# Gathered messages of a graph layer through three PSUM banks instead of two

## The chip, the cores and the metric

One NeuronCore of a Trainium2 chip runs the whole kernel. The metric is device time in microseconds, as the median of several executions; less is better. Besides those there is one profiled execution, whose trace the rows further down come from.

## The reference, cut to what matters

```python
def gnn(x, W, edge_row, edge_col, edge_val):       # 12500 nodes x 256, 200000 edges
    support = jnp.matmul(x, W)
    msgs = support[edge_col] * edge_val[:, None]
    return jax.ops.segment_sum(msgs, edge_row, num_segments=12500)

x = x + gnn(_layernorm(x), L0_gnn_W, src, dst, edge_weight)      # src: row summed into, sorted dst: row gathered
x = x + ffn(_layernorm(x)[None], ...)[0]           # top-1 mixture of 8 experts, 256 -> 1024 -> 256
```

The edges come sorted by `dst`, the row that is gathered; the sum goes by `src`, which is in random order.

## The kernel before, in words

The kernel has four parts, one after the other. First it sorts: the 200000 edges stand in 112 chunks (`CH`) of 14 x 128, and a pass over the chunks works out to which place in a DRAM table called `bounce` each edge's message goes, so that messages of one block of 128 target nodes lie together; beside it `support = layernorm(x) @ W` is computed and stored as two float32r halves, high and low, in `support_dram`. Second, the **message stage** gathers the messages of each chunk and scatters them to `bounce`. Third, `sum_buckets` fetches the table again, block by block, and sums it with weighted one-hot matmuls (line 1712). Last come the routing and the experts.

The change touches the message stage alone. Its loops run over chunks, four to a turn (`CU`, `turns`, lines 437 to 440: the first turn and the last are written out, the ones between are a hardware loop). Each engine has its program written out by hand, and only counted semaphores tie them. For a chunk `s`:

- SP (`windows`, lines 523 to 530) loads the 128 rows of `support_dram` from which all of the chunk's edges gather into `win[:, k]`, 256 KB; it has four such buffers and waits on `g_m` until PE is done with chunk `s - 4`.
- DVE builds in `select` (lines 1020 to 1037) the selection matrices for PE's permutation of the edges; in `place_messages` (line 1058) it makes the one-hot gather matrices `oht` (line 1066), four per chunk, in two sets; `fields` (line 1039) takes the permuted edge fields out of PSUM into `dstc`, into the tail of the message rows and into `put`, the target rows. `fields` waits until the scatters of four chunks before have landed (`g_sent[k]`, line 1042), since `msg` and `put` have four slots.
- PE (`messages`, lines 1687 to 1701) has a fixed order: `permute` of the next chunk (14 small matmuls, line 1658, PSUM bank 0), `gather` for q = 0, 1, 2, `spread` of the next chunk (16 matmuls, line 1669, banks 1 to 4), `gather` for q = 3. A gather `q` holds two **pairs**; a pair is two messages to a partition, four matmuls of 128x256 (line 1680), that fill one bank of 128x512. A chunk has eight pairs (`CW // 2`), which go to banks 5 and 6 in turn. Bank 7 is used by nothing in this stage.
- ACT (`evict`, lines 1413 to 1419) copies each pair from its bank into `msg` (line 1418) and counts `g_msg` up.
- POOL (`send_rows`, lines 686 to 694) sends after every second pair one indirect DMA: 128 rows of 4128 bytes from `msg` to `bounce`, at the rows in `put`; rows without an edge are out of bounds and dropped. That is four scatters a chunk.

`since(pe, g_msg, n)` (line 410) is a wait until `n` evictions are done; a count that is a number of zero or less is left out. Before a pair writes its bank, line 1677 waits for `s * 8 + pair - 1` evictions, that is for the eviction of the pair two before it.

Of the kernel before, what the change touches and what calls it, by code (L numbers as in the profile page):

```python
# [5 lines left out]
def bass_gnn_then_top1_ffn(  # L6
# [23 lines left out]
    ACT = mybir.ActivationFunctionType  # L30
# [3 lines left out]
    N, D = x.shape  # L34
# [33 lines left out]
    CW = PL * K4  # L68
# [42 lines left out]
    with ctx:  # L111
# [3 lines left out]
        def sem(name):  # L115
            return ctx.enter_context(nc.semaphore(name))
# [54 lines left out]
        def sb_in(stack, name, shape, dt=f32):  # L171
            return stack.enter_context(nc.sbuf_tensor(name, shape, dt))
# [74 lines left out]
        oht = sb_in(chunk, "oht", [P, 2, CW, P], f32r)  # L247
# [4 lines left out]
        def oh2(slot):  # L252

            return msg[:, 2 * BPL + slot // 2, slot % 2 * K4 * P:(slot % 2 + 1) * K4 * P].rearrange("p (k m) -> p k m", k=K4)
# [26 lines left out]
        ps = ctx.enter_context(nc.psum_tensor("ps", [P, 8, 512], f32))  # L281
# [63 lines left out]
        g_msg = sem("g_msg")  # L345
# [64 lines left out]
        def since(eng, semaphore, count):  # L410

            if isinstance(count, int) and count <= 0:
                return
            eng.wait_ge(semaphore, count)
# [20 lines left out]
        def turns(eng, n, body):  # L435

            body(0)
            with eng.Fori(1, n - 1) as it:
                body(it)
            body(n - 1)  # L440
# [879 lines left out]
        def _(act):  # L1320
# [91 lines left out]
            with act.If(is_local > 0):  # L1412
                def evict(it):
                    for k in range(CU):
                        s = it * CU + k
                        for pair in range(CW // 2):
                            act.wait_ge(g_m, s * (CW // 2) + pair + 1)
                            nc.scalar.activation(msg[:, k * PL + pair // 2, pair % 2 * 2 * D:(pair % 2 + 1) * 2 * D],  # L1418
                                                 ps[:, 5 + pair % 2, :], ACT.Copy).then_inc(g_msg, 1)
                turns(act, CITER, evict)  # L1420
            with act.Else():
                with act.Fori(0, TILES) as s:
# [105 lines left out]
        def _(pe):  # L1528

            pe.wait_ge(s_const, 31)  # L1530
            for c in range(TC):
# [5 lines left out]
                for n, table in enumerate((srcR, dstR, wR)):  # L1537
                    done = nc.tensor.transpose(ps[:, 1 + c % 2, n * P:(n + 1) * P], table[:, c, :], ident[:, :])
# [113 lines left out]
            with pe.If(is_local > 0):  # L1652
                def permute(s, r):
                    pe.wait_ge(g_sel, s + 1)

                    since(pe, g_fld, s)
                    for t in range(CT):
                        done = nc.tensor.matmul(ps[:, 0, 0:5 * CW].rearrange("p (n c) -> p n c", n=5), sel[:, r, t, :],  # L1658
                                                fld[:, r, :, t, :], start=t == 0, stop=t == CT - 1)
                    done.then_inc(g_perm, 1)  # L1660

                def spread(s, k):

                    pe.wait_ge(g_fld, s + 1)
                    for q in range(PL):
                        since(pe, g_oht, (s - 1) * PL + q + 1)
                        for i in range(K4):
                            c = q * K4 + i
                            done = nc.tensor.matmul(ps[:, 1 + q, i * P:(i + 1) * P], dstc[:, k, c:c + 1].to_broadcast([P, P]),  # L1669
                                                    ident_b[:, :], start=True, stop=True)  # L1670
                        done.then_inc(g_bc, 1)

                def gather(s, k, q):
                    pe.wait_ge(g_oht, s * PL + q + 1)
                    for pair in range(2 * q, 2 * q + 2):

                        since(pe, g_msg, s * (CW // 2) + pair - 1)
                        for i in range(2):
                            for part in range(2):
                                done = nc.tensor.matmul(ps[:, 5 + pair % 2, i * D:(i + 1) * D], oht[:, k % 2, pair * 2 + i, :],  # L1680
                                                        win[:, k, part * D:(part + 1) * D], start=part == 0, stop=part == 1)
                        done.then_inc(g_m, 1)

                permute(0, 0)
                spread(0, 0)

                def messages(it):
                    last = isinstance(it, int) and it == CITER - 1
                    for k in range(CU):
                        s = it * CU + k  # L1690
                        more = not (last and k == CU - 1)
                        if more:
                            permute(s + 1, (k + 1) % 2)
                        pe.wait_ge(g_win[k], it * 16 + 16)
                        gather(s, k, 0)
                        gather(s, k, 1)
                        gather(s, k, 2)
                        if more:
                            spread(s + 1, (k + 1) % CU)
                        gather(s, k, 3)  # L1700
                turns(pe, CITER, messages)

                def sum_buckets(it):
                    for i in range(BU):
                        b = it * BU + i

                        since(pe, h_xr, b - 1)
                        for j in range(BPL):
                            slot = i % 2 * BPL + j
                            pe.wait_ge(h_oh, b * BPL + j + 1)  # L1710
                            for k in range(K4):
                                done = nc.tensor.matmul(ps[:, i % 2, 0:D], oh2(slot)[:, k, :], msg[:, slot, k * D:(k + 1) * D],  # L1712
                                                        start=j == 0 and k == 0, stop=j == BPL - 1 and k == K4 - 1)
                            done.then_inc(h_y, 1)
                turns(pe, BITER, sum_buckets)
# [139 lines left out]
```

## Time and profile before

| | us |
|---|---|
| median of 3 executions | 2864.91 (2864.14 to 2866.78) |
| profiled execution, its own time | 2864.28 |
| its span in the trace | 2862.1 |
| message stage in the trace, first gather matmul to last scatter issued | 470.3 to 1181.8 |
| PE busy, of the span | 2591.4 (91%) |
| DVE / POOL / ACT busy | 2229.3 / 1394.2 / 1078.2 |

The span runs from the first instruction recorded to the last. PE's busy time is modelled from pipelined matmuls, so a share near 100% need not be PE at its peak; PEld is the weight load that overlaps it. A wait stands at the instruction that waited, with the engine and line that released it. The DMA share is the mean over the core's 16 DMA engines of the time that their packets took; packets overlap a little, so it can pass 1.

### The profile page before, as it was taken

How to read it: one execution, taken by the hardware profiler on the slowest of the kernel's cores; microseconds unless marked ns; L12 is line 12 of the kernel's file. 1: busy time of each engine (PE TensorE's matmuls, PEld its weight loads, DVE VectorE, ACT ScalarE, POOL GpSimd, SP SyncE). 2: the span in 40 equal slices, each digit the busy share in tenths (PEclk: the TensorE clock that was granted, in tenths of full speed). 3: DMA queues.
4: the chain of work that ended last, by engine and by line, in shares of the span. 5: the costliest groups of instructions: out<-in, count | busy, mean ns of one | idle time of the engine just before them, and what ended most of it. 6: DMA issues, size and time to landing. Idle time of an engine off the chain costs nothing.

```text
span 2862.1 us, 61675 instructions
## 1 busy us (share of the span) xinstructions
PE 2591.4 (91%) x18983; PEld 2305.8 (81%) x18984; DVE 2229.3 (78%) x6085; ACT 1078.2 (38%) x2261; POOL 1394.2 (49%) x1365
## 2 busy tenths in 40 slices
PE   2888887999999999799999999999996999999996
PEld 2677776888888888688888888888895878878885
DVE  7888887888888888588888988888554677766675
ACT  0454554666666666300000000000263544554453
POOL 1122223666666666655555555555276243332333
PEclk7899998999999999899999999999855999999998
DMA  4478786999999999998888887888743131220221
GB/s 123 173 267 306 269 319 256 355 359 356 359 357 356 354 362 356 344 373 293 266 267 265 268 264 263 269 262 268 243 165 109 44 113 47 75 79 27 79 76 40
DMA packets 277508, 674.24 MB, mean 236 GB/s; under 512 B 44619, under 2 KB 112860, under 8 KB 277327
## 3 DMA queue, kind: packets, MB, share of 16 engines
q0 software_dynamic: 145920, 469.77, 46.3%
q1 hardware_dynamic: 131407, 202.33, 20.6%
q8 instruction: 80, 1.31, 0.2%
q14 instruction: 101, 0.83, 0.1%
HBM read 351.44 MB, written 376.23 MB: 254 GB/s over the span
## 4 chain that ended last, share of the span: by engine, by line
PE 75%; ACT 9%; DVE 8%; issue 4%; DMA 2%; DVEq 1%; POOL 1%; SPq 0%; ACTq 0%; POOLq 0%
PE ps L1712 30%; PE ps L1680 14%; PE ps L1816 8%; PE ps L1803 6%; ACT msg L1418 5%; PE ps L1669 4%; PE ps L1596 3%; PE ps L1548 3%; PE ps L1765 2%; PE ps L1658 2%; PE ps L1749 1%; ACT h L1500 1%; DMA fin_rows<-buf 1%; ACT hT L1506 1%; PE ps L1639 1%
## 5 line engine op out<-in xcount | busy, mean ns | idle before, releaser
L1712 PE MATMUL ps<-msg 128*128 128x256 f32 x3920 | 848.6, 380 | 15.8 <-DVE msg L1103 15.8
L1712 PEld LDWEIGHTS ps<-msg 128*128 128x128 f32 x3920 | 746.3, 190 | 117.9 <-DVE msg L1103 16.0
L710 POOL DMA_INDIRECT msg<-bounce,take_ring x490 | 489.6, 999 | 356.9 <-issue 353.7
L692 POOL DMA_INDIRECT bounce<-msg,put x448 | 483.9, 1080 | 243.7 <-issue 124.4
L1680 PE MATMUL ps<-win,oht 128*128 128x256 f32 x3584 | 543.5, 294 | 48.5 <-ACT msg L1418 48.5
L1418 ACT ACTIVATE msg<-ps 128x512 f32<-128x512 f32 x896 | 487.4, 596 | 239.2 <-PE ps L1680 239.2
L1103 DVE TENSOR_SCALAR msg<-iota,codes,msg 128x128 f32<-128x128 f32 x1960 | 551.2, 355 | 18.0
L1680 PEld LDWEIGHTS ps<-win,oht 128*128 128x128 f32 x3584 | 458.3, 190 | 94.1 <-ACT msg L1418 85.8
L1066 DVE TENSOR_SCALAR oht<-ps,iota_p 128x512 fp32r<-128x512 f32 x448 | 305.4, 744 | 118.5 <-PE ps L1669 117.5
L1324 ACT ACTIVATE sd<-ve 128x7 f32<-128x7 f32 x28 | 6.0, 214 | 883.0 <-DVE ve L811 883.0
L1816 PE MATMUL ps<-w2p,hT 128*128 128x256 f32 x2304 | 297.3, 288 | 14.1 <-DVE hT L1277 13.9
L1816 PEld LDWEIGHTS ps<-w2p,hT 128*128 128x128 f32 x2304 | 285.3, 195 | 23.4 <-DVE hT L1277 21.3
L1803 PE MATMUL ps<-fxT,w1p 128*128 128x512 f32 x1152 | 272.9, 397 | 15.1 <-issue 11.4
L784 POOL DMA_INDIRECT out_dram<-res,fidx x128 | 141.3, 1104 | 293.4 <-DVE res L1301 234.0
L1803 PEld LDWEIGHTS ps<-fxT,w1p 128*128 128x128 f32 x1152 | 219.3, 192 | 61.9 <-issue 12.1
L673 POOL TENSOR_TENSOR sout<-swhole,sout 128x256 fp32r<-128x256 f32 x98 | 84.7, 865 | 359.9 <-ACT swhole L1356 359.9
L1500 ACT ACTIVATE h<-ps,b1s 128x512 f32<-128x512 f32 x192 | 133.0, 692 | 265.2 <-PE ps L1803 210.4
L1277 DVE TENSOR_TENSOR hT<-h,hT 128x512 fp32r<-128x512 f32 x192 | 128.2, 692 | 115.0 <-ACT hT L1506 112.4
L1099 DVE TENSOR_SCALAR codes<-msg,used 128x4 f32<-128x4 f32 x490 | 121.9, 249 | 63.5 <-DMA msg<-bounce,take_ring 38.8
L1506 ACT ACTIVATE hT<-ps,b1s 128x512 fp32r<-128x512 f32 x192 | 132.9, 692 | 0.0
L759 POOL DMA_INDIRECT buf<-xr,slots x98 | 96.0, 980 | 70.6 <-DVE slots L1222 45.6
L1548 PEld LDWEIGHTS ps<-ohb,from_h 128*128 128x128 f16 x1568 | 84.2, 102 | 55.0 <-issue 25.6
(225 smaller groups left out, 3215.8 us busy)
## 6 DMA issues: line engine op xcount, KB each, us to landing
bounce<-zero SPq DMA_DIRECT2D x13, 3612.0 KB, 15.2
win<-support_dram SPq DMA_DIRECT2D x112, 256.0 KB, 6.0
support_dram<-sout SPq DMA_DIRECT2D x14, 1792.0 KB, 13.7
buf<-zero SPq DMA_DIRECT2D x13, 1280.0 KB, 18.0
fin_rows<-buf SPq DMA_DIRECT2D x32, 520.0 KB, 3.7
xin<-in_x_dram SPq DMA_DIRECT2D x13, 896.0 KB, 6.1
xr<-in_x_dram SPq DMA_DIRECT2D x13, 896.0 KB, 19.3
out_dram<-xr SPq DMA_DIRECT2D x13, 896.0 KB
```

The costliest lines, as they stand in the source:

```text
L692: pool.indirect_dma_start(out=bounce, out_offset=bass.IndirectOffsetOnAxis(ap=put[:, k, r:r + 1], axis=0), in_=msg[:, k * PL + r, :], in_o ...
L710: pool.indirect_dma_start(out=msg[:, slot, :], out_offset=None, in_=bounce, in_offset=bass.IndirectOffsetOnAxis(ap=take_ring[:, i // GB, i ...
L1066: nc.vector.tensor_scalar(oht[:, k % 2, q * K4:(q + 1) * K4, :].rearrange("p c m -> p (c m)"), ps[:, 1 + q, :], iota_p[:, 0:1], None, ALU. ...
L1103: done = nc.vector.tensor_scalar(oh2(slot)[:, k, :], iota_1[:, :], codes[:, i % 2, j, k:k + 1], msg[:, slot, K4 * D + K4 + k:K4 * D + K4 + ...
L1418: nc.scalar.activation(msg[:, k * PL + pair // 2, pair % 2 * 2 * D:(pair % 2 + 1) * 2 * D], ps[:, 5 + pair % 2, :], ACT.Copy).then_inc(g_m ...
L1500: nc.scalar.activation(h32[:, f % 4, :], ps[:, HB[f % 4], :], ACT.Relu, bias=b1s[:, bass.ds(e, 1), f])
L1506: nc.scalar.activation(hT[:, 0, f, :], ps[:, HB[f % 4], :], ACT.Relu, bias=b1s[:, bass.ds(e, 1), f]).then_inc(f_hs, 1)
L1548: done = nc.tensor.matmul(ps[:, 0, 0:BLOCKS], from_h[:, :], ohb[:, r, t, :], start=t == 0, stop=t == CT - 1)
L1680: done = nc.tensor.matmul(ps[:, 5 + pair % 2, i * D:(i + 1) * D], oht[:, k % 2, pair * 2 + i, :], win[:, k, part * D:(part + 1) * D], star ...
L1712: done = nc.tensor.matmul(ps[:, i % 2, 0:D], oh2(slot)[:, k, :], msg[:, slot, k * D:(k + 1) * D], start=j == 0 and k == 0, stop=j == BPL - ...
L1803: last = nc.tensor.matmul(ps[:, HB[f % 4], :], w1p[e][:, a, k, f * P:(f + 1) * P], fxT[:, b, k, :], start=k == 0 and a + b == 0, stop=k == ...
L1816: last = nc.tensor.matmul(ps[:, 5 + i // 2, i % 2 * D:(i % 2 + 1) * D], hT[:, a, f, i * P:(i + 1) * P], w2p[e][:, b, f, :], start=f == 0 a ...
```

## The change

Pair `p` of a chunk goes to bank `5 + p % 3` instead of `5 + p % 2`, on PE and on ACT. The wait ahead of a pair is set to the last pair that used the bank: for pairs 3 to 7 the pair three before it. As 8 is not a multiple of 3, the last pairs of a chunk lie in banks 5 (pair 6) and 6 (pair 7), and the next chunk begins with bank 5 again: pair 0 waits for pair 6 of the chunk before, pair 1 for pair 7, both as before the change, and pair 2 for pair 5 (bank 7).

```diff
@@ evict, ACT @@
-                                                 ps[:, 5 + pair % 2, :], ACT.Copy).then_inc(g_msg, 1)
+                                                 ps[:, 5 + pair % 3, :], ACT.Copy).then_inc(g_msg, 1)
@@ gather, PE @@
-                        since(pe, g_msg, s * (CW // 2) + pair - 1)
+                        since(pe, g_msg, s * (CW // 2) + (pair - 2 if pair > 2 else (-1, 0, -2)[pair]))
                         for i in range(2):
                             for part in range(2):
-                                done = nc.tensor.matmul(ps[:, 5 + pair % 2, i * D:(i + 1) * D], oht[:, k % 2, pair * 2 + i, :],
+                                done = nc.tensor.matmul(ps[:, 5 + pair % 3, i * D:(i + 1) * D], oht[:, k % 2, pair * 2 + i, :],
                                                         win[:, k, part * D:(part + 1) * D], start=part == 0, stop=part == 1)
```

No instruction is added or taken away.

## Rows read from the trace of the kernel before

**Rows 1.** The page: the chain that ended last, by line.

```profile
PE ps L1712 30%; PE ps L1680 14%; PE ps L1816 8%; PE ps L1803 6%; ACT msg L1418 5%; PE ps L1669 4%; PE ps L1596 3%; PE ps L1548 3%; PE ps L1765 2%; PE ps L1658 2%; PE ps L1749 1%; ACT h L1500 1%; DMA fin_rows<-buf 1%; ACT hT L1506 1%; PE ps L1639 1%
```

**Rows 2.** That chain in order of time, one chunk: start us, us, what.

```profile
801.68 0.61 ACT msg L1418
...
802.33 0.75 PE ps L1680 x4
...
803.11 0.61 ACT msg L1418
...
803.76 1.23 PE ps L1680 x8
804.99 0.91 PE ps L1669 x16
805.90 1.00 PE ps L1680 x8
806.90 0.52 PE ps L1658 x14
```

**Rows 3.** Timeline, 800 to 814: start us, us, engine line op [idle before <-releaser].

```profile
802.33 1.02 PEld L1680 LDWEIGHTS ps<-win,oht 128*128 128x128 f32 x8 [0.41 <-ACT msg L1418]
...
803.11 1.09 ACT L1418 ACTIVATE msg<-ps 128x512 f32<-128x512 f32 x2 [0.34 <-PE ps L1680]
...
803.76 1.03 PEld L1680 LDWEIGHTS ps<-win,oht 128*128 128x128 f32 x8 [0.41 <-ACT msg L1418]
...
808.65 1.02 PEld L1680 LDWEIGHTS ps<-win,oht 128*128 128x128 f32 x8 [0.42 <-ACT msg L1418]
```

**Rows 4.** Waits, 470 to 1181: who waited <- for whom: us, times, longest.

```profile
PEld ps L1680 <- ACT msg L1418: 85.8, 208, 0.4
...
DVE oht L1066 <- PE ps L1669: 116.8, 110, 3.4
```

**Rows 5.** Timeline of POOL, 814 to 846: the scatters around a long wait.

```profile
814.74 0.96 POOL L692 DMA_INDIRECT bounce<-msg,put  x1 [0.79 <-ACT msg L1418]
816.28 1.46 POOL L692 DMA_INDIRECT bounce<-msg,put  x1 [0.58 <-issue]
820.25 0.96 POOL L692 DMA_INDIRECT bounce<-msg,put  x1 [2.52 <-ACT msg L1418]
...
830.07 0.97 POOL L692 DMA_INDIRECT bounce<-msg,put  x1 [0.30 <-issue]
831.34 0.96 POOL L692 DMA_INDIRECT bounce<-msg,put  x1 [0.30 <-issue]
```

**Rows 6.** Stretches: sum, engines busy, granted clock, DMA share, GB/s.

```profile
480.00:650.00 170.00, 158.48 (x1670) 145.38 (x1669) 141.12 (x323) 116.66 (x215) 115.47 (x107) 1.00 0.96 357
690.00:815.00 125.00, 116.87 (x1233) 107.10 (x1232) 103.67 (x239) 85.76 (x159) 85.86 (x80) 1.00 0.97 359
```

**Rows 7.** The same view: 12.66 us each, just after three of POOL's long waits.

```profile
662.00:674.66 12.66, 11.83 (x126) 10.83 (x126) 10.54 (x25) 8.70 (x16) 9.78 (x10) 1.00 0.97 369
828.00:840.66 12.66, 11.83 (x127) 10.85 (x126) 10.55 (x25) 8.71 (x17) 9.33 (x10) 1.00 1.00 384
993.00:1005.66 12.66, 11.83 (x126) 10.83 (x125) 10.53 (x25) 8.71 (x17) 9.50 (x9) 1.00 0.98 376
```

**Rows 8.** The same view: the start of the sums, and a fill of DRAM from SBUF.

```profile
1196.00:1226.00 30.00, 29.93 (x128) 26.01 (x129) 25.66 (x96) 0.00 (x0) 17.55 (x18) 0.92 1.05 392
108.00:124.00 16.00, 14.66 (x194) 12.61 (x192) 13.89 (x26) 8.59 (x32) 4.64 (x4) 1.00 1.03 405
```

**Rows 9.** The DMA view, 476 to 546, then 1000 to 1100: windows, size, median us to landing.

```profile
win<-support_dram SPq DMA_DIRECT2D x11, 256.0 KB, 3.9
...
win<-support_dram SPq DMA_DIRECT2D x16, 256.0 KB, 6.3
```

**Rows 10.** Stretches of 0.4 us about the time a window's packets begin to move.

```profile
802.00:802.40 0.40, 0.19 (x3) 0.07 (x1) 0.37 (x3) 0.40 (x2) 0.32 (x1) 1.00 0.91 227
802.40:802.80 0.40, 0.40 (x4) 0.40 (x4) 0.40 (x2) 0.37 (x1) 0.40 (x1) 1.00 0.91 222
802.80:803.20 0.40, 0.40 (x6) 0.40 (x5) 0.40 (x1) 0.09 (x1) 0.24 (x1) 1.00 0.86 257
```

## The prediction

> **What bounds the kernel now.** I read the chain that ended last first, to see what the touched lines are worth: the gather matmuls (L1680) hold 14% of the span and their eviction (L1418) 5% [rows 1]. So the eviction, on an engine busy 38% of the time, is on the path for some 5% of it, and only in the message stage. Then the same chain in order of time for one chunk [rows 2]. The reader is to see a turn that repeats every 6.33 us: permute 0.52, gathers, twice an eviction of 0.61 that PE has to sit out, then gathers, spread 0.91, gathers. The timeline says what the eviction costs PE [rows 3]: the weight loads stand idle for 0.41 us twice a chunk (802.33 and 803.76; 808.65 is the next chunk's first), always on ACT. The list of waits gives the total, 85.8 us in 208 waits [rows 4]; 112 chunks have 224, so some records are missing, and 224 x 0.41 = 92 us. Last I read the stretches, because a stage can have a second limit under its first. There it is: through the stage the DMA engines are 0.96 to 0.97 busy and move 357 to 359 GB/s [rows 6].
>
> **The banks, step by step.** A pair costs PE 0.51 us (eight weight loads in 1.02) [rows 3]. From a pair's first matmul to the next use of its bank at distance two go 1.43 us: pair 2 starts at 802.33, its eviction at 803.11, and pair 4 starts at 803.76 [rows 3]. At distance two PE has only 1.02 us of other work, and 0.41 is missing. At distance three it has 1.53 us, 0.10 more than is needed, so the waits of pairs 3, 4 and 5 go. ACT takes 1.09 us for two evictions, 0.545 each, against PE's 0.51 for a pair; over six pairs in a row it falls behind by at most 5 x 0.035 = 0.18 us, but the bank of pair 5 is needed back only after the evictions of pairs 0 to 2, where the lag is 0.07. Pairs 6 and 7 have the spread (0.91) before them. Pairs 0 and 1 keep distance two; what hides their eviction is the permute of 0.52, which makes 1.54 us against 1.43. If that cover failed by 0.1, it would cost 0.1 us a chunk, on PE alone. PE's own turn is then 6.33 - 0.82 = 5.51 us. Nothing moves to another queue and no DMA is added.
>
> **What is late next.** ACT needs 8 x 0.545 = 4.4 us a chunk. DVE is busy 103.67 of 125 us, 5.25 a chunk, and waits for PE's spread now [rows 4, 6]; it would follow down to that. POOL spaces its scatters by 1.27 us when nothing holds it (830.07 to 831.34) [rows 5], and one in a chunk takes 1.46 instead of 0.96, so 4 x 1.27 + 0.5 = 5.6 us. These three let the stage come to 5.5 or 5.6.
>
> The DMA engines do not. A chunk moves 359 GB/s x 6.33 us = 2.27 MB, which the change leaves alone. What they can do at most, the stage shows by itself. Several times POOL stands still for 2.5 us and then sends at 1.27 us spacing until it has caught up [rows 5]; in those stretches the queue of scatters is always full, while PE and the window loads go on as ever. Three such stretches moved 369, 384 and 376 GB/s at shares of 0.97, 1.00 and 0.98 [rows 7]. That is the nearest row: same packets, same neighbours. Upper bounds from farther off are 392 GB/s (reads of the same table beside loads of x) and 405 (plain fills) [rows 8]; the lower bound is the 357 to 359 of now. I take the mean of the three, 376: 2.27 MB / 376 = 6.04 us a chunk, 0.29 less than now. The ends are 6.33 (nothing) and 2.27 / 405 = 5.61.
>
> Of PE's 0.82 us a chunk, then, 0.29 becomes time and 0.53 turns into a new wait. It goes back by `fields` on DVE, which waits for the scatters of four chunks before; queued behind it on DVE are `select` and the next `oht`, and PE's spread and permute wait for those. POOL's long waits cost nothing more as long as scatters stand in the queue.
>
> The sum: 108 chunks have a window load beside them (the last four are loaded ahead), 108 x 0.29 = 31 us. The profiled execution took 2864.28, so 2833; the median of the runs shown lies 0.6 higher, so 2834. The other stages keep their instructions and I cost them at nothing: they begin when the last scatter has landed, and the clock granted in the stage is already 1.00 [rows 6].
>
> The rate can be set against a page. The stage moves 357 to 359 GB/s [rows 6], other stretches 384 to 405 [rows 7, 8]. The Trainium skill (DMA: Bandwidth & Descriptors, Specifications) gives an HBM limit of about 358 GB/s per core. By that rule the stage would be at its ceiling now, and the sum 0 instead of 31; the trace disagrees in rows 7 and 8.
>
> **The rivals.**
>
> *One limit is already reached (chance 0.24).* Two mechanisms, one price. Either memory takes no more than the 358 GB/s of scattered writes with reads beside, or one of the 16 DMA engines is behind the others: a transfer is done when its last part has landed, and windows landed 3.9 us after issue early in the stage and 6.3 us later, at the same mean share [rows 9]. A queue that grows at a constant load is one that is full somewhere. If that engine needs 6.27 to 6.33 us a chunk, the gain is 0 to 6 us, plus some 3 us for the last four chunks, which have no window: 2856 to 2865. For it speaks row 9; against it, that the landings stop growing at 6.3, and rows 7. About half of this chance lies within 0.2%. The memory limit, which is the Trainium skill's rule of above (same page, Specifications), has 0.06 of the 0.24; its time is 2865.
>
> *DMA keeps up (0.10).* Packets may take less time when the queue is deep, as in the 392 and 405 GB/s [rows 8]. Then the stage goes to 5.9 at 384 and down to PE's 5.51: at most 92 us, 2773, with POOL's 5.6 in the way at 2785. Against it: these rates belong to one direction or to contiguous rows, and a window's start costs the scatters a dip each time [rows 10].
>
> *Slower (0.08).* That dip is the mechanism: for 1.2 us a chunk the engines move 227, 222 and 257 GB/s instead of 384 [rows 10], a loss of 0.4 x (157 + 162 + 127) / 384 = 0.46 us. A full queue of scatters meets each window load. If the dip then lasts twice as long, a chunk takes 6.04 + 0.46 = 6.50 us, and the kernel 0.17 x 108 = 18 us more: 2883. It decides from 0.29 us of added dip on. In rows 7 the queue was full and the dip did not grow, which is why the chance is small.
>
> *The change does not do what it says.* If the wait of pairs 0 and 1 came up in full, PE's turn would be 5.51 + 0.41 = 5.92 us, still under the 6.04 of the DMA engines; so this rival costs nothing and gets no chance of its own.
>
> **How the numbers follow.** The forecast, DMA-bound at 369 to 392 GB/s, has 0.58: 5.79 to 6.16 us a chunk, 18 to 58 us, its own range 2807 to 2847, and 2834 in it. With 0.24, 0.10 and 0.08 for the others that is 1. The range: up to 2864 it takes in the reached limit; at the low end I stop at 2812, 5.84 us a chunk, since the forecast's cases faster than 389 GB/s and most of the second rival together hold little more than 0.12. Left out are these and the slower case, 0.2. A measurement of this kernel can tell about 0.2%, 6 us, from no change. Faster by more: 0.58 + 0.10 + half of 0.24 = 0.80. Within it: the other half and a bit of the last case, 0.13. Slower: 0.07.
>
> **What would show it.** In the profile after: L1680's wait on L1418 falls from 85.8 us [rows 4] to under 10, which shows the banks right. In its place PE waits at L1669 or L1658 for DVE, and DVE at L1044, the first line of `fields`, for scatters to land; that wait is absent now. The stage's stretches show a DMA share of 1.00 or more and 370 to 385 GB/s, and windows land later than 6.3 us. The stage, 711.5 us now, takes about 680. It is wrong if L1680 still waits for ACT, if the rate stays at 359 although DVE waits for landings (first rival), if PE shows no wait and the stage takes 620 (second), or if stretches with a full queue move less than 359 (third).

## The result, and the profile after

The changed kernel takes 2860.76 us (median of 19 runs) against 2865.16 us for the kernel before (19 runs): a ratio of 0.9985, 95% interval 0.9978 to 0.9991. That is 4.4 us, a gain within the 0.2% that the prediction called no change; 31 us had been forecast. The profiled execution has a span of 2858.1 us against 2862.1.

First the waits of the message stage, 470 to 1181 us, in the trace after; they answer to [rows 4].

```profile
DVE dstc L1044 <- DMA bounce<-msg,put: 102.6, 103, 1.1
...
PEld ps L1669 <- DVE msg L1048: 39.9, 97, 0.5
PEld ps L1658 <- DVE fld L1033: 27.1, 76, 0.4
...
PEld ps L1680 <- ACT msg L1418: 12.0, 63, 0.2
```

The wait for ACT fell from 85.8 us to 12.0, a fresh wait of DVE for landed scatters is there (102.6 us in 103 waits, about one a chunk), and PE stands behind DVE. The banks did what they were meant to, and the stage's new wait is where the prediction put it. The timeline of one chunk after, beside [rows 2, 3]:

```profile
801.91 2.94 PEld L1680 LDWEIGHTS ps<-win,oht 128*128 128x128 f32 x24 [0.19 <-ACT msg L1418]
...
804.76 0.17 DVE L1044 CAST dstc<-ps 128x16 bf16<-128x16 f32 x1 [0.99 <-DMA bounce<-msg,put]
...
805.25 0.90 PEld L1669 LDWEIGHTS ps<-ident_b,dstc 128*128 128x128 bf16 x16 [0.40 <-DVE msg L1048]
...
807.48 0.54 PEld L1658 LDWEIGHTS ps<-fld,sel 128*128 128x128 bf16 x14 [0.35 <-DVE fld L1033]
```

Six pairs (24 matmuls) now run in one piece. But the same instructions come back after 6.3 us, as before: permute at 801.18 and 807.48.

Next the stretches, columns as in [rows 6]: two in the stage, and two behind its last matmul.

```profile
480.00:650.00 170.00, 161.32 (x1748) 150.01 (x1747) 146.65 (x336) 116.40 (x226) 124.96 (x113) 1.00 0.97 373
690.00:815.00 125.00, 116.38 (x1232) 105.83 (x1231) 104.17 (x240) 81.65 (x159) 89.52 (x80) 1.00 0.95 358
1165.00:1171.00 6.00, 0.00 (x0) 0.00 (x0) 0.00 (x0) 0.57 (x2) 2.61 (x3) 0.74 0.71 278
1172.00:1179.00 7.00, 0.00 (x0) 0.00 (x0) 0.00 (x0) 0.00 (x0) 0.00 (x0) 0.50 0.06 23
```

Here the result explains itself. For the first 170 us the stage ran ahead, at 373 GB/s. Then it fell back to 358, the rate of before, at a share of only 0.95. And at its end, when PE, ACT and POOL had long finished, DMA went on for 7 us at a share of 0.06 and 23 GB/s: that is one of the 16 (1/16 = 0.0625) working off scatters that the others had finished by 1172. The stage, taken from its first scatter to the loads of x that wait for the last landing, was 474.1 to 1185.6 = 711.5 us before and is 472.1 to 1179.1 = 707.0 after, 6.31 us a chunk. PE is done earlier by far: its last gather matmul starts at 1164.6 instead of 1180.0.

```profile
L692 POOL DMA_INDIRECT bounce<-msg,put x448: 962/965/1889, 472.1 to 1167.3; - x150
```

That row (durations, then first and last start) shows POOL's last scatter issued at 1167.3; it used to be 1181.8. From there to the last landing go 11.8 us, where it was 3.8 before.

### The profile page after: what moved, and what is told of

It reads as the page before. It is cut to its first block, busy times and chain, and to the rows that moved or that the text cites. A ratio compares the mean times of both kernels' runs of the same rounds, so it can differ in the third digit from the quotient of the medians.

```text
span 2858.1 us, 61674 instructions
## 1 busy us (share of the span) xinstructions
PE 2583.2 (90%) x18983; PEld 2298.5 (80%) x18984; DVE 2227.9 (78%) x6085; ACT 1053.9 (37%) x2261; POOL 1417.3 (50%) x1365
## 4 chain that ended last, share of the span: by engine, by line
PE 60%; DMA 14%; DVE 9%; issue 7%; ACT 6%; POOL 1%; DVEq 1%; SPq 0%; ACTq 0%; POOLq 0%
PE ps L1712 30%; DMA bounce<-msg,put 13%; PE ps L1816 8%; PE ps L1803 7%; PE ps L1596 3%; PE ps L1548 3%; PE ps L1765 2%; ACT msg L1418 2%; PE ps L1680 2%; PE ps L1749 1%; ACT h L1500 1%; ACT hT L1506 1%; PE ps L1658 1%; POOL bounce L692 1%; DMA fin_rows<-buf 1%
## 5 line engine op out<-in xcount | busy, mean ns | idle before, releaser
L692 POOL DMA_INDIRECT bounce<-msg,put x448 | 505.9, 1129 | 209.1 <-ACT msg L1418 138.5
L1418 ACT ACTIVATE msg<-ps 128x512 f32<-128x512 f32 x896 | 463.1, 607 | 250.1 <-PE ps L1680 250.0
L1680 PE MATMUL ps<-win,oht 128*128 128x256 f32 x3584 | 486.8, 289 | 4.9 <-ACT msg L1418 0.3
L1680 PEld LDWEIGHTS ps<-win,oht 128*128 128x128 f32 x3584 | 445.1, 190 | 17.8 <-ACT msg L1418 12.0
L1669 PE MATMUL ps<-ident_b,dstc 128*128 128x128 bf16 x1792 | 120.3, 221 | 22.4 <-DVE msg L1048 20.2
L1669 PEld LDWEIGHTS ps<-ident_b,dstc 128*128 128x128 bf16 x1792 | 101.1, 98 | 43.1 <-DVE msg L1048 41.5
```

Source lines behind the costliest of these rows:

```text
L692: pool.indirect_dma_start(out=bounce, out_offset=bass.IndirectOffsetOnAxis(ap=put[:, k, r:r + 1], axis=0), in_=msg[:, k * PL + r, :], in_o ...
L1680: done = nc.tensor.matmul(ps[:, 5 + pair % 3, i * D:(i + 1) * D], oht[:, k % 2, pair * 2 + i, :], win[:, k, part * D:(part + 1) * D], star ...
```

## The experiments

Of the two mechanisms in the first rival, I called them "one engine" and "memory". Diffs are against the kernel named, and `...` marks lines left out; times without an interval come from one execution, with 2863.7 us (run 8: 2863.9) for the kernel before on the same chip.

**1. No window loads, three banks.** Only the first turn's four loads are left; most messages are then gathered from the wrong rows, and the routing that follows sees other data, so only the stage is compared closely.

```diff
-                        since(sp, g_m, (s - CU + 1) * (CW // 2))
                         sp.dma_start(win[:, k, :].bitcast(f32), support_dram[bass.ds(at, P), :]).then_inc(g_win[k], 16)
-                turns(sp, CITER, windows)
+                windows(0)
...
-                        pe.wait_ge(g_win[k], it * 16 + 16)
+                        pe.wait_ge(g_win[k], 16)
```

> The changed kernel, with the 256 KB windows loaded for the first four chunks only; the other 108 loads are left out, so most messages are gathered from the wrong rows. Two theories of why the three banks gave 4 us. One engine: one of the 16 DMA engines needs 6.3 us for a chunk with its share of scatters and window, the others less. Memory: all engines together can move no more than 358 GB/s here. Both expect the limit to give way: one engine says its scatters alone take 4 x 1.3 = 5.2 us a chunk, memory says 2.01 MB / 358 = 5.6. Then PE's 5.51 or POOL's 5.6 us a chunk is the next limit, the stage takes 620 to 640 us and the kernel 2780 to 2795. Were the DMA engines not the limit at all, it would stay near 2860.

**2. The same on the kernel with two banks.**

> The kernel before, two banks, with the same loads left out. Both theories expect PE and ACT to set the pace as in the trace of before, 6.33 us a chunk: about 2865, with L1680's wait on ACT still 80 to 90 us. The difference to the run with three banks, 70 to 90 us, is then what the banks are worth when the DMA engines have room.

Measured: 2754.4 and 2821.65 us. The stages took 472.1 to 1120.6 = 648.5 us (5.79 a chunk) and 475.2 to 1186.9 = 711.7 us (6.35). Against expectation the two-bank kernel did not stay at 2865; as its stage is as long as in the trace of before, the missing 42 us lie in later stages, on other data; the 2754.4 of three banks has such a part too, behind its stage (1631.6 us, where the changed kernel has 1679.0), so its distance to the 2780 to 2795 expected says little. The stage was expected at 620 to 640 us. The pair differs by 67 us, all but 4 of them in the stage. So the third bank is worth 63 us once windows don't load the DMA engines, and the limit in the changed kernel is theirs. But 5.79 is more than the 5.2 or 5.6 that either theory gave, and DVE still waited 43 us for landings. The end of that stage, three banks:

```profile
1115.00:1120.00 5.00, 0.00 (x0) 0.00 (x0) 0.00 (x0) 0.00 (x0) 0.00 (x0) 0.50 0.06 25
```

One engine is again the last, without any window load.

**3. Windows of half the size.** The high half alone, read for both parts (the low half of the messages is wrong).

```diff
-sp.dma_start(win[:, k, :].bitcast(f32), support_dram[bass.ds(at, P), :])
+sp.dma_start(win[:, k, 0:D].bitcast(f32), support_dram[bass.ds(at, P), 0:D])
...
-                                                        win[:, k, part * D:(part + 1) * D], start=part == 0, stop=part == 1)
+                                                        win[:, k, 0:D], start=part == 0, stop=part == 1)
```

> The changed kernel with windows of half the size: 128 rows of 1 KB, the high half alone, which the gather reads for both of its parts, so the low half of the messages is wrong. If one engine loses 1.1 us a chunk to a window of 2 KB rows (6.3 less the 5.2 of scatters alone) and that goes by bytes, a chunk takes 5.75 us and the kernel some 2800. If it goes by the load and not by its bytes, a chunk stays near 6.2 and the kernel at 2850 or more. Memory at 358 GB/s expects 2.14 MB / 358 = 5.98 us a chunk, 2825.

Measured: 2830.8 us; stage 475.2 to 1150.8 = 675.6 us, 6.03 a chunk. With 5.79 at no window and 6.31 at a whole one, the half costs 0.24 and the whole 0.52 us: it goes about by bytes. My 1.1 us for a window was wrong; the other half of it stays when the windows go. Memory's 5.98 for this run looked as good as anything; what speaks against it is the share of 0.92 and 351 GB/s in this run's stretch from 690 to 815, under the 373 that the changed kernel itself reached.

**4. Which engine is it?** Two scatters to unused rows behind the last one. In the first, block `b` of 8 partitions sends `b mod 8` rows and drops the others; in the second, blocks 0 to 7 drop all and 8 to 15 send all. How DVE makes the target rows `enc` is left out here.

```diff
                 turns(pool, CITER, send_rows)
+                for n in range(2):
+                    pool.indirect_dma_start(out=bounce, out_offset=bass.IndirectOffsetOnAxis(ap=enc[:, n:n + 1], axis=0),
+                                            in_=msg[:, n, :], in_offset=None, bounds_check=BLOCKS * BCAP - 1,
+                                            oob_is_err=False).then_inc(s_encd, 16)
+                    pool.wait_ge(s_encd, 16 * n + 16)
```

> The changed kernel with two more scatters behind the last, to unused rows of the table: of the first, block b of 8 partitions sends b mod 8 rows and drops the rest, of the second blocks 0 to 7 drop all and 8 to 15 send all. If one engine is the last to reach them, the packets of 4128 bytes that it moves for the two give the block of partitions that it serves, as the others are done by then. One engine expects the 25 GB/s stretch of some 7 us at the stage's end again, and a single block in it. Memory expects no such stretch of one engine. Time within 6 us of the changed kernel.

Measured: 2870.0 us, 9 us over the changed kernel and not the 6 I had allowed, since POOL waits for each of the two. The stretch of one engine was there again. The DMA view of its last part, first for the last real scatter (1178.43 to 1179.72); columns are packets, bytes, rate, and how many were small:

```profile
DMA packets 9, 0.03 MB, mean 26 GB/s; under 512 B 1, under 2 KB 1, under 8 KB 9
```

Then the added one, in three pieces: 1179.725 to 1180.049, 1180.05 to 1180.06, 1180.061 to 1181.2.

```profile
DMA packets 2, 0.01 MB, mean 25 GB/s; under 512 B 0, under 2 KB 0, under 8 KB 2
DMA packets 2, 0.00 MB, mean 1 GB/s; under 512 B 2, under 2 KB 2, under 8 KB 2
DMA packets 5, 0.02 MB, mean 15 GB/s; under 512 B 1, under 2 KB 1, under 8 KB 5
```

The real scatter is eight rows and one small packet, the count on the semaphore. The added one has three small packets: the count and two dropped rows. So the slow engine sends 6 rows of 8. I took an engine to serve eight neighbouring partitions, and so went on with two candidates: block 6 (partitions 48 to 55) and block 14 (112 to 119).

The order of the packets says otherwise. Block 6 or 14, taken in order, would be six rows and then two dropped ones. The pieces above are two rows, two dropped ones, then four rows and the count. So this engine takes its eight partitions in two groups of four, a first with two rows to send and a second with four. Partitions 16 to 19 with 48 to 51 give that, and so do 80 to 83 with 112 to 115. The line of the real scatter decides between these: the last scatter of the stage drops far more rows than others (in the trace of before, its stretch of 1183.6 to 1185.5 has 55 small packets: the 16 counts, at most two of the scatter before, and some 37 dropped rows), so partitions from about 91 up send nothing in it, and yet the slow engine moved all its eight rows. Block 14, and 112 to 115 with it, is out by this; runs 5 and 6 show the same in another way.

The second added scatter could not tell the candidates apart: POOL had waited, the slow engine was no longer behind, and loads of x ran beside it. A dropped row, this run shows too, costs its engine next to nothing. In every chunk the dropped rows (on average some 7 of 128 places: the stage sends 54145 rows in 448 scatters) stand on the last partitions, with engines that are not the slow one.

**5 and 6. Turn the rows, so that the dropped ones fall to the slow engine.** Row `j` of a scatter goes to partition `(j - S) mod 128`; nothing but constants made at the start changes, with two small instructions of POOL more there, and no work is left out. S = 8 puts the dropped rows on the partitions up to 119, the upper part of block 14 first, and S = 72 on those up to 55, in block 6. The diff leaves out the counts on the semaphore of the constants.

```diff
-            count(iota_pb[:, :], [[1, P]])
+            count(iota_pb[:, 0:P - S], [[1, P - S]], base=S)
+            count(iota_pb[:, P - S:P], [[1, S]])
...
-            count(iota_r[:, :], [[1, CROWS]])
+            count(iota_r[:, 0:CROWS - PL * S], [[1, CROWS - PL * S]], base=PL * S)
+            count(iota_r[:, CROWS - PL * S:CROWS], [[1, PL * S]])
...
-            count(planeno[:, :, :], [[0, HALF], [1, PL]], by_row=PL)
+            count(planeno[:, :, :], [[0, HALF], [1, PL]], base=PL * S, by_row=PL)
...
+            pool.tensor_scalar(planew[:, :, :], planeno[:, :, :], float(CROWS), float(-CROWS), ALU.is_ge, ALU.mult)
...
+            pool.tensor_tensor(out=planeno[:, :, :], in0=planeno[:, :, :], in1=planew[:, :, :], op=ALU.add)
```

> The changed kernel with a chunk's rows turned by 8 partitions: row j stands on partition (j - 8) mod 128, so the some 6 rows of 128 that each scatter drops lie on partitions 114 to 119 (block 14) and no longer on 122 to 127 (block 15). The engine that came last in the run with two added scatters moved 6 rows of 8 in the first of them, which is the pattern of block 6 or of block 14. One engine expects: if it is block 14, it now moves 2 rows of 8, the others set the pace at 5.8 to 6.1 us a chunk, the kernel takes 2805 to 2840, and no 25 GB/s stretch of 7 us stands at the stage's end; if it is block 6, nothing changes, 2861. Memory at 358 GB/s expects 2861 in any case, as the bytes are the same.

> The same with the rows turned by 72 partitions, so that the dropped rows lie on partitions 50 to 55 (block 6). One engine expects the gain here if block 6 is the slow engine's, and 2861 if block 14 is: exactly one of the two turns gains 20 to 55 us. Memory expects 2861.

Measured: S = 8 gives 2864.97 us, ratio to the kernel before 0.9997 (0.9987 to 1.0006); S = 72 gives 2831.64 us, ratio 0.9892 (0.9875 to 0.9908); the profiled execution of S = 72 was the fastest of four, 2826.6 us. Exactly one of the two gains, so the slow engine has rows on partitions 48 to 55 and none that S = 8 relieved, and memory at 358 GB/s is out: the bytes are the same in both. With the order of the packets in run 4, partitions 16 to 19 and 48 to 51 fit all of these runs; with some 7 dropped rows, S = 72 then takes about three of its eight rows from the slow engine (an estimate), which is enough. The stretches, first of S = 8, then of S = 72:

```profile
690.00:815.00 125.00, 116.50 (x1231) 106.08 (x1230) 104.32 (x239) 82.34 (x160) 89.60 (x79) 1.00 0.95 357
```

```profile
480.00:1130.00 650.00, 630.49 (x6793) 586.24 (x6791) 575.80 (x1310) 453.00 (x878) 474.07 (x439) 1.00 0.99 380
```

And what followed the last matmuls of the stage, S = 8, then S = 72:

```profile
1173.00:1179.00 6.00, 0.00 (x0) 0.00 (x0) 0.00 (x0) 0.00 (x0) 0.00 (x0) 0.50 0.06 25
```

```profile
1138.00:1139.00 1.00, 0.00 (x0) 0.00 (x0) 0.00 (x0) 0.00 (x0) 0.00 (x0) 0.50 0.81 322
1139.00:1140.00 1.00, 0.00 (x0) 0.00 (x0) 0.00 (x0) 0.00 (x0) 0.00 (x0) 0.50 0.51 198
1140.00:1141.00 1.00, 0.00 (x0) 0.00 (x0) 0.00 (x0) 0.00 (x0) 0.00 (x0) 0.50 0.24 91
1141.00:1142.00 1.00, 0.00 (x0) 0.00 (x0) 0.00 (x0) 0.00 (x0) 0.00 (x0) 0.50 0.07 25
```

With S = 72 the stage moves 380 GB/s over 650 us at a share of 0.99, and at its end the engines stop within some 3 us of each other, not 8. With S = 8 the stage is as long as in the changed kernel, 473.6 to 1179.8 = 706.2 us. With S = 72 it lasts 473.7 to 1142.8 = 669.1 us, 5.97 a chunk. DVE still waits for landings, 67.4 us in all: the share of 0.99 says that now the other engines are full. Of the kernels that leave nothing out this is the fastest, 33 us ahead of the kernel before.

**7. The turn alone, with two banks.** The diff of 6 on the kernel before.

> The kernel before, two banks, with the rows turned by 72 partitions. If the turn and the third bank each only remove one limit of two, then here PE and ACT still set the pace at 6.33 us a chunk and the kernel stays within 6 us of 2865; the turned three-bank kernel took 2831.6. If instead the turn is worth its 30 us by itself (a slow engine that already held up the two-bank kernel), it takes 2830 to 2850.

Measured: 2868.77 us, ratio 1.0014 (1.0004 to 1.0023), and the eviction (L1423 in this kernel) holds PE's weight loads (L1685) as long as before, where it was 85.8 us in the same window [rows 4]. The second line is the windows' time to landing at 1000 to 1100 us, which was 6.3 [rows 9]:

```profile
PEld ps L1685 <- ACT msg L1423: 85.7, 208, 0.4
...
win<-support_dram SPq DMA_DIRECT2D x16, 256.0 KB, 3.9
```

So the windows now land after 3.9 us late in the stage as early, at the same pace of PE: the growth to 6.3 was the slow engine falling behind.

The turn by itself gains nothing. The third bank by itself gained 4 us, and the two together 33. Each takes away one of two limits that stood at nearly the same height: PE with ACT at 6.33 us a chunk (6.35 if the stage's ends are shared out over the chunks), the slow engine at 6.31.

**8. Turn, three banks, no window loads.** Diffs of 1 and 6 together, most messages wrong as in 1.

> Three banks, rows turned by 72, and windows loaded for the first four chunks only (most messages wrong). Without the turn, the run without windows still had 5.79 us a chunk and a stretch of one engine at 25 GB/s at the end. If that engine was the limit there too, it goes to PE's or POOL's own 5.5 to 5.65 us a chunk now, DVE's wait for scatters falls from 43 us to under 10, and the kernel takes 2735 to 2745. If something else held it at 5.79, it stays at 2754.

Measured: 2720.5 us, better than either figure; stage 472.5 to 1082.6 = 610.1 us, 5.45 a chunk. DVE waits for no scatter of the stage, and PE is never idle:

```profile
690.00:815.00 125.00, 125.00 (x1445) 122.97 (x1444) 122.20 (x278) 95.66 (x186) 96.67 (x94) 1.00 0.93 371
```

Against run 1 (one execution each, on different chips) the turn gives 38 us of stage, so the 5.79 there was the slow engine as well. Against run 2 the two give 711.7 - 610.1 = 102 us: what PE had to gain, once nothing else is in the way, where the prediction's second rival had at most 92.

## Why the prediction was wrong, step by step

**The banks, PE's own turn of 5.51 us: right.** The waits for ACT went, but for some 0.19 us in 63 waits, in the timeline at pair 0, which the permute was to hide in full, and with the DMA engines out of the way (run 8) the turn is 5.45 us.

**What is late next: right as to what and where.** The DMA engines, through `fields` on DVE, at L1044, then L1669 and L1658 on PE.

**The step that failed is the rate of the DMA engines.** "I take the mean of the three, 376: 2.27 MB / 376 = 6.04 us a chunk, 0.29 less than now." A rate summed over 16 engines says when the bytes are moved; a scatter is done when its slowest part has landed. The three stretches after POOL's waits [rows 7] have a mean share near 1.0, and whether one engine of the 16 caught up with the others is nothing that a sum shows. The slow engine's 6.31 us a chunk was the term, not 6.04; 0.04 us a chunk instead of 0.29 are the 4 us. The Trainium skill (DMA: Bandwidth & Descriptors, Why a DMA increments its semaphore by 16 and not by 1) says that the engines of a transfer finish independently and only the full 16 means that all has landed; the trace agrees: at the end of the stage one engine works on at 23 GB/s, and POOL's and SP's next transfers wait for it, 11.8 us from the last scatter on. The number itself was sound for the other engines: with the slow engine relieved (run 6) the stage moved 380 GB/s, 5.97 us a chunk (in its fastest execution), with a median of 2831.6 us where the sum gave 2834. That is another kernel, and no merit of the forecast for this one.

**The first rival was the case, at 0.24.** Of its two mechanisms it was the engine, and its time of 2856 to 2865 holds the measured 2860.8. Its sign came too, a rate of 358 although DVE waits for landings. The row that showed it was there: windows that land after 3.9 us and later after 6.3 at an unchanged load [rows 9], which run 7 puts down to the slow engine. I set against it that the landings stop growing, which rows 7 seemed to support; neither speaks of one engine. The other mechanism was memory at its limit. The Trainium skill (DMA: Bandwidth & Descriptors, Specifications) has that limit at about 358 GB/s; it agreed with 357 to 359 by chance, as run 6 moved 380 for 650 us.

**"DMA keeps up" and "slower"** did not come about. That the dip at a window's start grows with full queues, no run showed: by runs 1 and 3 a window costs the slow engine 0.52 us, about in proportion to its bytes.

**The other stages: right.** The 4 us of the spans are the 4.5 us of this stage.

## What to carry to other kernels

When a stage looks bound by waits between two engines, its DMA share near 1 says that a second limit is close, but not how close: read it for the slowest engine, not for the mean. A stretch after the last issue in which the share is 1/16, or a landing time that grows at a constant load, gives that engine away. And where one of two equal limits is removed, try it together with the other: here 4 us, nothing (0.14% slower), and 33 us for both. The turn is a change of three constants, which decide on whose partitions the dropped rows stand.

## What was not expected of the hardware

One of the 16 DMA engines is slower than the others when all work, on two chips alike (runs 1 to 4 on one, run 5 on the other); on a third, runs 7 and 8 show what its relief does. Its partitions in a scatter are two groups of four; 16 to 19 and 48 to 51 fit every run. Alone, at the stage's end, it takes 1.3 us for its 8 rows of 4128 bytes, 25 GB/s, or 5.2 us for a chunk's four scatters. While the others work it takes 5.79 us without window loads, 6.03 with half and 6.31 with whole windows, and the others need no more than 5.97 for theirs with whole windows (run 6). So it is not slow by itself but loses 0.6 us a chunk while the others are busy. To what it loses them, and why this engine does, stays open: no run here took the other engines' traffic away and kept its own.

Dropped rows of an indirect scatter cost their engine a small packet of some 9 ns each (the second piece of run 4's trace), so empty places at the end of the partitions leave a few engines with less work, and it can be chosen which.
